# PSUM operands for VectorE's two-tensor products, and a GpSimd pause ahead of the loop, in an attention-gate and mixture-of-experts kernel

## The diff under test

Scores of batch 0 are read from PSUM by the adjacency, which no longer waits for a copy. For later batches tanh and 1+tanh are written to a PSUM bank, and the residual's base is written to PSUM for all batches. For expert chunks the silu is written in place over gate in PSUM; VectorE multiplies it by c, and then multiplies that by up (before: silu times up, then times c). The first addition to the residual moves from the adjacency (slot 5) to the start of `finish_x2` (slot 7), and the base from slot 3 to slot 6. GpSimd makes five pieces of `w_lo`, waits until `y` of batch 0 is done, and then makes the other two of its early seven. The tail's down product with `w_lo` takes all 128 rows, after the low part of h is there.

```diff
--- before.py
+++ after.py
@@ -65,6 +65,7 @@
 WCOLS = PIECE * (len(PIECES) - 1) + 512
 RING = 5
 EARLY = 7
+QUIET = 5
 
 
 WARM_LOAD, WARM_COPY, WARM_TOPK, WARM_Y = 7, 3, 7, 12
@@ -201,9 +202,17 @@
                 return (misc_ps, down_ps[1])[r][:, 0:NTOK]
             return later_sim_bank(b)[:, r * NTOK:(r + 1) * NTOK]
 
-        def batches_of_sim(b):
-
-            return b + 2
+        def th1_of(b, r):
+
+            return th1[:, r, :] if b == 0 else th_ps[:, r * NTOK:(r + 1) * NTOK]
+
+        def base_bank(b):
+
+            return gate_ps[1] if b == 0 else th_ps
+
+        def adjT_bank(b):
+
+            return up_ps[0] if b == 0 else misc_ps
 
         def yT_bank(b, k):
 
@@ -216,12 +225,9 @@
         def qk_bank(b):
             return (up_ps[1], gate_ps[0], gate_ps[1], up_ps[0])[b]
 
-        def hidden_made(eng, s):
-
-            if C_SLOT <= s % SLOTS < PAIRS:
-                eng.wait_ge(hid_done, s // SLOTS * C_SLOTS + s % SLOTS - C_SLOT + 1)
-            else:
-                eng.wait_ge(t2_done, s + 1)
+        def shared_cols(m):
+
+            return min(max(SH_CH - 2 * m, 0), 2) * NTOK
 
         def low_made(eng, s):
 
@@ -285,7 +291,7 @@
                 for c in range(2):
                     pe.wait_ge(adj_done, 2 * b + c + 1)
                     for r in range(2):
-                        last = pe.transpose(misc_ps[:, r * NTOK + c * P:r * NTOK + (c + 1) * P],
+                        last = pe.transpose(adjT_bank(b)[:, r * NTOK + c * P:r * NTOK + (c + 1) * P],
                                             adj[:, c, r * P:(r + 1) * P], ident)
                 last.then_inc(adjT_ready, 1)
 
@@ -362,12 +368,11 @@
                 if m == PAIRS:
 
                     col = wd_at(CHUNKS)[1]
-                    for n, (rows, w) in enumerate(((slice(P - TAIL, P), w_lo), (slice(0, P), w_hi))):
-                        if n == 1:
-                            low_made(pe, s)
+                    low_made(pe, s)
+                    for w in (w_hi, w_lo):
                         for r in range(2):
-                            last = pe.matmul(down_ps[1][:, r * D:(r + 1) * D], h_hi[rows, s % 3, r * P:(r + 1) * P],
-                                             w[rows, col:col + D], start=False, stop=(n == 1), skip_group_check=True)
+                            last = pe.matmul(down_ps[1][:, r * D:(r + 1) * D], h_hi[:, s % 3, r * P:(r + 1) * P],
+                                             w[:, col:col + D], start=False, stop=(w is w_lo), skip_group_check=True)
                     last.then_inc(down_done, 1)
                     return
 
@@ -406,8 +411,8 @@
             transpose_adj(0)
             keep_warm(WARM_Y)
             pe.wait_ge(x2_done, 1)
+            pe.wait_ge(sim_copied, NB - 1)
             transpose_y(0)
-            pe.wait_ge(sim_copied, batches_of_sim(NB - 1))
             for s in range(NSLOT):
                 g, m = s // SLOTS, s % SLOTS
                 gate_up(s, between={0: lambda: logits(g), 1: lambda: transpose_comb(g)}.get(m))
@@ -436,28 +441,35 @@
                 act.activation(kT[:, b * NTOK:(b + 1) * NTOK], qk_bank(b)[DC:2 * DC, 0:NTOK], ACT.Copy).then_inc(k_copied, 1)
 
             def copy_sim(b):
+                act.wait_ge(sim_ready, 2 * b + 2)
+                act.activation(sim[:, b - 1, :, :], later_sim_bank(b)[:, :], ACT.Copy).then_inc(sim_copied, 1)
+
+            def tanh_sim(b):
+
                 if b == 0:
                     for r in range(2):
                         act.wait_ge(topk_step, 3 + r)
-                        act.activation(sim[:, 0, r, :], sim_bank(0, r), ACT.Copy).then_inc(sim_copied, 1)
+                        act.activation(th1[:, r, :], sim_bank(0, r), ACT.Tanh, scale=1.0 / 32).then_inc(tanh_done, 1)
+                    act.wait_ge(tanh_done, 2)
+                    act.activation(th1[:, :, :], th1[:, :, :], ACT.Copy, bias=1.0).then_inc(th1_done, 1)
+                    return
+                act.wait_ge(sim_copied, b)
+                if b >= 2:
+                    act.wait_ge(x2a_done, b)
+                act.activation(th_ps[:, :], sim[:, b - 1, :, :], ACT.Tanh, scale=1.0 / 32).then_inc(tanh_done, 1)
+                act.wait_ge(tanh_done, b + 2)
+                act.activation(th_ps[:, :], th_ps[:, :], ACT.Copy, bias=1.0).then_inc(th1_done, 1)
+
+            def residual_base(b):
+
+                act.wait_ge(ln1_done, b + 1)
+                if b == 0:
+                    act.wait_ge(q_copied, 3)
+                    act.wait_ge(k_copied, 3)
                 else:
-                    act.wait_ge(sim_ready, 2 * b + 2)
-                    act.activation(sim[:, b, :, :], later_sim_bank(b)[:, :], ACT.Copy).then_inc(sim_copied, 1)
-
-            def tanh_sim(b):
-
-                act.wait_ge(sim_copied, batches_of_sim(b))
-                if b >= 1:
-                    act.wait_ge(adj_done, 2 * b)
-                act.activation(th1[:, :, :], sim[:, b, :, :], ACT.Tanh, scale=1.0 / 32).then_inc(tanh_done, 1)
-                act.wait_ge(tanh_done, b + 1)
-                act.activation(th1[:, :, :], th1[:, :, :], ACT.Copy, bias=1.0).then_inc(th1_done, 1)
-
-            def residual_base(b):
-
-                act.wait_ge(ln1_done, b + 1)
-                for r in range(2):
-                    act.activation(xs[:, 2 * b + r, :], xs[:, 2 * b + r, :], ACT.Identity,
+                    act.wait_ge(adj_done, 2 * (b + 1))
+                for r in range(2):
+                    act.activation(base_bank(b)[:, r * D:(r + 1) * D], xs[:, 2 * b + r, :], ACT.Identity,
                                    bias=ln1[:, b, 3, r:r + 1], scale=ln1[:, b, 2, r:r + 1]).then_inc(base_done, 1)
 
             def split_y(b):
@@ -476,17 +488,24 @@
                 act.activation(cT[:, :], misc_ps[0:E, 0:NTOK], ACT.Copy).then_inc(cT_copied, 1)
 
             def silu(s):
+
+                m = s % SLOTS
                 act.wait_ge(gu_ready, s + 1)
                 if s >= 2:
                     act.wait_ge(t2_done, s - 1)
-                if s % SLOTS < PAIRS:
-                    act.activation(silu_sb[:, s % 2, :], gate_ps[s % 2][:, :], ACT.Silu).then_inc(silu_done, 1)
+                if m < PAIRS:
+                    shared = shared_cols(m)
+                    if shared < 512:
+                        last = act.activation(gate_ps[s % 2][:, shared:], gate_ps[s % 2][:, shared:], ACT.Silu)
+                    if shared > 0:
+                        last = act.activation(silu_sb[:, s % 2, 0:shared], gate_ps[s % 2][:, 0:shared], ACT.Silu)
+                    last.then_inc(silu_done, 1)
                 else:
                     act.activation(silu_sb[P - TAIL:P, s % 2, 0:NTOK], gate_ps[s % 2][0:TAIL, 0:NTOK],
                                    ACT.Silu).then_inc(silu_done, 1)
 
             def hidden_hi(s):
-                hidden_made(act, s)
+                act.wait_ge(t2_done, s + 1)
                 if s >= 3:
                     act.wait_ge(down_done, s - 2)
                 rows, cols = (slice(0, P), 512) if s % SLOTS < PAIRS else (slice(P - TAIL, P), NTOK)
@@ -500,7 +519,6 @@
             act.activation(tscal[:, 2:3], scal_sb[:, 2:3], ACT.Tanh, scale=0.5).then_inc(tscal_done, 1)
             copy_q(0)
             weights_hi(0)
-            copy_sim(0)
             tanh_sim(0)
             for n in range(1, EARLY):
                 weights_hi(n)
@@ -524,7 +542,7 @@
                 silu(s)
                 if g == 0 and EARLY + m < len(PIECES):
                     weights_hi(EARLY + m)
-                if m == 3 and g + 1 < NB:
+                if m == 6 and g + 1 < NB:
                     residual_base(g + 1)
                 if m == 8 and g + 1 < NB:
                     split_y(g + 1)
@@ -584,18 +602,20 @@
                     dve.wait_ge(adjT_ready, b)
                 for r in range(2):
                     dve.wait_ge(topk_step, (b + 1) * (4 * ROUNDS - 2) - 1 + r)
-                    dve.scalar_tensor_tensor(adj[:, r, :], sim[:, b, r, :], top8[:, r, kth:kth + 1], th1[:, r, :],
+                    scores = sim_bank(0, r) if b == 0 else sim[:, b - 1, r, :]
+                    dve.scalar_tensor_tensor(adj[:, r, :], scores, top8[:, r, kth:kth + 1], th1_of(b, r),
                                              ALU.is_ge, ALU.mult).then_inc(adj_done, 1)
+
+            def finish_x2(b):
+
+                xb = xs[:, 2 * b:2 * b + 2, :]
                 dve.wait_ge(adj_done, 2 * (b + 1))
                 dve.wait_ge(base_done, 2 * (b + 1))
-                xb = xs[:, 2 * b:2 * b + 2, :]
-                dve.scalar_tensor_tensor(xb, adj[:, :, :], c_adj, xb, ALU.mult, ALU.add).then_inc(x2a_done, 1)
-
-            def finish_x2(b):
-                xb = xs[:, 2 * b:2 * b + 2, :]
+                dve.scalar_tensor_tensor(xb, adj[:, :, :], c_adj, base_bank(b)[:, :].rearrange("p (r n) -> p r n", r=2),
+                                         ALU.mult, ALU.add).then_inc(x2a_done, 1)
                 dve.wait_ge(x2a_done, b + 1)
```

(74 more changed lines are left out.)

## What the kernel has to compute

```python
sim = einsum(Q, K) / 16                       # 256x256 per batch
kth = top_k(sim, 76)[-1]                      # per row
A = sigmoid(sim) * (sim >= kth); A = (A + A.T) / 2
x = x + tanh(g_xattn) * ((1 - gamma) * layernorm(x) + gamma * A)
y = layernorm(x)
h = silu(y @ w_gate[e]) * (y @ w_up[e])       # every expert e
moe = sum_e combine[e] * (h @ w_down[e])      # combine: top 2 of softmax(y @ gate_w)
shared = (silu(y @ sw_gate) * (y @ sw_up)) @ sw_down
x = x + tanh(g_ffn) * (moe + shared * sigmoid(y @ shared_gate_w))
```

## The kernel as it stood

| what | value |
|---|---|
| median of 3 runs | 191.37 us (189.72 to 192.32) |
| profiled execution, its own time | 191.69 us |
| its span | 189.9 us |
| TensorE (PE) busy | 174.8 us (92%) |
| VectorE (DVE) busy | 146.2 us (77%) |
| GpSimd (POOL) busy | 84.5 us (44%) |
| ScalarE (ACT) busy | 73.5 us (39%) |
| mean granted TensorE clock | 0.928 |
| the same, 25 to 29 us | 0.50 |
| the same, 62 to 63 us | 1.00 |
| the same, 64 to 66 us | 0.50 |
| the same, 66 to 71 us | 0.57 |
| the same, 71 to 76 us | 1.00 |

### One profiled run, no edit

One profiled execution on the slowest core, in us unless ns is written; L12 is line 12 of the kernel. 1 busy time (PEld: TensorE's weight loads), 2 busy tenths in 40 slices (PEclk: granted clock), 3 DMA queues, 4 the chain that ended last, 5 costly groups with the idle time before them and its releaser, 6 DMA issues.

```text
span 189.9 us, 3590 instructions
## 1 busy us (share of the span) xinstructions
PE 174.8 (92%) x1317; PEld 160.0 (84%) x1317; DVE 146.2 (77%) x432; ACT 73.5 (39%) x130; POOL 84.5 (44%) x88
## 2 busy tenths in 40 slices
PE   7599576999998499999999999999999999999993
PEld 2175133999898499999999999999999999999992
DVE  0899998889997988979988899799796744332243
ACT  3699403474345025432333263331423333233240
POOL 2598938087667842046025421450434222223330
PEclk9955559999999659999999999999999999999999
DMA  5997762122000000021000000400000004000001
GB/s 153 317 400 230 217 199 70 44 26 57 3 0 2 0 7 0 0 34 52 0 3 0 2 3 0 81 6 0 0 5 0 0 0 86 0 0 5 0 0 55
DMA packets 4881, 9.77 MB, mean 51 GB/s; under 512 B 480, under 2 KB 3120, under 8 KB 4864
## 3 DMA queue, kind: packets, MB, share of 16 engines
q1 hardware_dynamic: 4816, 9.47, 17.1%
q0 software_dynamic: 48, 0.08, 0.1%
HBM read 7.98 MB, written 1.05 MB: 48 GB/s over the span
## 4 chain that ended last, share of the span: by engine, by line
PE 71%; DVE 23%; issue 2%; ACT 1%; POOL 1%; DVEq 0%; ACTq 0%
PE gate L342 22%; PE up L342 20%; PE down L381 20%; DVE work L576 6%; DVE top L572 6%; DVE adj L587 4%; DVE h L684 3%; PE gate L390 2%; PE down L369 2%; DVE h L672 2%; DVE y L608 1%; PE misc L296 1%; PE misc L312 1%; PE misc L288 1%; PE misc L310 1%
## 5 line engine op out<-in xcount | busy, mean ns | idle before, releaser
L787 POOL TENSOR_TENSOR h_lo<-h,h_hi 128x512 fp32r<-128x512 f32 x32 | 41.5, 1297 | 89.3 <-ACT h_hi L493 89.3
L493 ACT ACTIVATE h_hi<-h 128x512 fp32r<-128x512 f32 (+1 forms) x36 | 21.9, 608 | 56.7 <-DVE h L684 48.7
L672 DVE TENSOR_TENSOR h<-silu_sb,up 128x512 f32<-128x512 f32 x32 | 21.8, 681 | 25.2 <-ACT silu_sb L483 25.2
L342 PE MATMUL gate<-yT_hi,w_hi 128*128 128x256 f32 x136 | 36.6, 292 | 1.2 <-issue 0.8
L342 PE MATMUL gate<-yT_hi,w_lo 128*128 128x256 f32 x136 | 35.2, 282 | 0.0
L342 PE MATMUL up<-yT_hi,w_lo 128*128 128x256 f32 x128 | 33.0, 282 | 0.0
L342 PE MATMUL up<-yT_hi,w_hi 128*128 128x256 f32 x128 | 33.0, 282 | 0.0
L381 PE MATMUL down<-w_hi,h_hi 128*128 128x256 f32 x128 | 31.9, 283 | 0.0
L381 PE MATMUL down<-w_lo,h_hi 128*128 128x256 f32 x128 | 31.7, 281 | 0.0
L782 POOL TENSOR_TENSOR w_lo<-raw,w_hi 128x1024 fp32r<-128x1024 f32 (+1 forms) x13 | 30.4, 2347 | 0.8 <-ACT w_hi L429 0.8
L483 ACT ACTIVATE silu_sb<-gate 128x512 f32<-128x512 f32 x32 | 19.0, 593 | 24.6 <-PE up L342 24.6
(11 more groups left out here) (116 smaller groups left out, 260.8 us busy)
## 6 DMA issues: line engine op xcount, KB each, us to landing
raw<-wpack SPq DMA_DIRECT2D x12, 512.0 KB, 4.4
xs<-x SPq DMA_DIRECT2D x4, 256.0 KB, 8.0
out<-xs SPq DMA_DIRECT2D x8, 128.0 KB, 2.2
c_sb<-cT SPq DMA_DIRECT2D x4, 128.0 KB
raw<-wpack SPq DMA_DIRECT2D x1, 256.0 KB, 2.6
qk_sb<-qk_in SPq DMA_DIRECT2D x1, 192.0 KB, 6.9
qk_sb<-qk_in SPq DMA_DIRECT2D x1, 96.0 KB, 2.4
const_sb<-const POOLq DMA_DIRECT2D x1, 80.0 KB, 3.5
```

The source lines that it names most:

```text
L342: last = pe.matmul(dst[s % 2][:, q * NTOK:(q + 1) * NTOK], w[:, wk], y_part[:, g, k * NTOK:(k + 1) * NTOK], start=(y_part is yT_hi and k = ...
L493: act.activation(h_hi[rows, s % 3, 0:cols], h32[rows, s % 2, 0:cols], ACT.Copy).then_inc(hhi_done, 1)
L672: dve.tensor_tensor(h, silu_sb[rows, s % 2, 0:cols], up[s % 2][rows, 0:cols], ALU.mult).then_inc(t2_done, 1)
L787: pool.tensor_tensor(h_lo[:, s % 3, :], h32[:, s % 2, :], h_hi[:, s % 3, :].bitcast(F32), ALU.subtract).then_inc(hlo_done, 1)
```

## Measured

The kernel now needs 5.9% less time.

| | before | after |
|---|---|---|
| median | 191.5 us (4 runs, 189.72 to 192.32) | 179.97 us (4 runs, 179.79 to 180.14) |
| span of the profiled execution | 189.9 us | 178.1 us |
| first gate matmul of the loop | 32.28 us | 27.28 us |
| mean granted TensorE clock | 0.928 | 0.977 |

The ratio is 0.941, with a 95% interval of 0.9343 to 0.9477: faster by 5.9%.

What follows compares the result with a forecast made beforehand. TensorE was taken to bound the loop, but not the way in or one place in the first batch. Savings of 4.1, 2.9 and 2.7 us make 9.7, less 0.5 for new waits: 191.4 - 9.2 = 182.2 us, between 179.6 and 187.0.

Steps and rivals of the forecast that it cites:

- the 0.5 held in reserve: Whole kernel: 0.5 us taken off the summed saving of 9.7 us, for new small waits.
- The way in: Ahead of the loop: adjacency saves 3.2 us and y, during GpSimd's pause, 1.9; 4.1 of these 5.1 counted.
- the 1 us held back for the warm-up matmuls: Ahead of the loop: only 4.1 of 5.1 us counted, since the transposes may now wait for the warm-up matmuls.
- The first batch's slots: First batch in the loop: TensorE's waits for VectorE's late adjacency, 2.9 us, and the half-speed clock afterwards, 2.7, both go.
- 2.9 us of waits for the adjacency's transposes: First batch: late adjacency keeps TensorE idle for 2.25 and 0.69 us ahead of its transposes; this goes.
- 2.7 at half clock: First batch, after the wait: granted clock 0.50 until about 70.5 us, 5.4 us at half speed, worth 2.7; this goes.
- a PSUM operand escapes the block: First batch's slots: silu times up, up in PSUM, takes 0.67 us beside GpSimd; the all-SBUF product with c takes 2.22.
- save nothing: Later batches: they have no TensorE waits, so the change gains nothing there.
- The feared 0.5 us in every expert slot: Strongest way to slower: TensorE waits about 0.5 us in each of 24 expert slots, 12 us return, time about 194.
- has the same number of matmuls: Tail: the number of matmuls stays the same; no saving was counted for it.

## Afterwards

### Why the prediction was right, and where its steps were off

The forecast was 182.2 us, between 179.6 and 187.0; measured were 179.97, near the low end. The main cause is what it named: VectorE operations with all tensors in SBUF stood still while GpSimd subtracted, and the change frees them, ahead of the loop by 5.0 us and in the first-batch stretch (from the loop's first matmul to the transposes of the next batch's y) by 6.5 us. With all these tensors back in SBUF and without GpSimd's pause, but with the new order of VectorE's work and the new tail, the kernel took 187.55 us, against 190.87 for the kernel before in the same session. So order and tail are worth 3.3 us, and placements and pause together 7.6 (187.55 to 179.97, in two sessions).

By the spans the gain was 11.8 us and the forecast 9.2. The change brought 0.9 us more than forecast ahead of the loop, 0.9 more in the first batch, and 0.6 from the transposes of the last batch's y to the end; the 0.5 held in reserve was not needed, and the two batches between cost 0.4.

- **The way in: mechanism right, size off.** Forecast 4.1 us, measured 5.0 (loop start 32.28 to 27.28). The adjacency fell from 4.17 to 0.86 us and the operation that makes y from 2.74 to 0.73. With the attention tiles (scores of batch 0, 1+tanh and the base of the residual) and the silu in SBUF and no pause, the loop started at 32.26 again. Either measure covers the adjacency, but of the two only the pause saves y: with the pause and the attention tiles in SBUF the start was 27.53, with the tiles in PSUM and no pause 29.52. The step that failed is the 1 us held back for the warm-up matmuls. The transposes of y started 0.56 us after y did, both in the changed kernel, where the warm-up matmuls took 2.75 us at a granted clock of 1.00, and with the attention tiles in SBUF, where they took 3.93 us, at 0.50 until 25 us.
- **The first batch's slots: the losses were named, but one was put down to the wrong edit.** Forecast were 2.9 us of waits for the adjacency's transposes and 2.7 at half clock, 5.6; measured 6.5. The difference is 3.0 instead of 2.7 for the rest, and a wait of 0.76 us earlier in the same stretch, which fell to 0.16. The forecast left that wait out; it came behind a half-width product with c that was held too (1.99 us instead of 0.43). The step "a PSUM operand escapes the block" holds for the adjacency: 0.87 us beside a piece of w_lo, against 3.98 from SBUF. For the product with c, the order did most of the work in this stretch. With the silu in SBUF and c still first, the product took 0.68 us beside the piece and the stretch was 34.5 us; with up first and c second, as before, c was held 2.2 to 2.3 us and the stretch was 37.1. So the new order of the products, unpriced in the prediction, is worth 2.6 us of the stretch, and PSUM for the silu 0.8 (34.5 to 33.6).
- **Over the whole kernel it is the other way round.** The same two steps bring 0.7 us for the order (182.32 to 181.61, which is within the spread; 1.0 by the spans) and 1.6 for PSUM (181.61 to 179.97). In the second and the third batch an all-SBUF product with c, though it came first, stood still under a subtraction of h_lo (1.40 us instead of 0.69), and the batch took 37.4 us instead of 37.1. How the held product reaches TensorE in those batches stays open.
- **With the attention tiles in SBUF the order is worth more.** With all tiles in SBUF and no pause, but c first, the stretch was 35.5 us; with up first and the pause, and tiles and silu in SBUF, it was 40.6, near the 40.2 of the kernel before. These 5 us are not the order's alone, since the two variants also differ in the pause.
- **Two losses had to meet.** The late c product uses up VectorE's margin, and the late adjacency then makes TensorE wait. Up first alone made the stretch 3.5 us longer and the attention tiles in SBUF alone 1.4, and neither lowered the clock in it; together they cost 7.0, with 2.93 us of waiting and the granted clock at 0.50, one of TensorE's two levels (1.2 GHz), until about 65 us.
- **Later batches "save nothing": right within half a us.** The two batches between the first and the last cost 0.37 us more (37.09 and 37.12 against 36.96 and 36.88). Gate and up banks are now released after both products: TensorE waited twice 0.3 us for the second product. With the old order and release they took 36.75 and 36.57. The feared 0.5 us in every expert slot, which would have made 194 us, did not appear: TensorE waited in two slots only.
- **The tail "has the same number of matmuls": a miss.** It does, but the four took 0.86 us with two of them over 64 rows and take 0.48 over 128. Put back alone, the half-row form cost 0.9 us (180.85 against 179.97; 0.7 by the spans).

The Trainium skill, "SBUF — State Buffer", section "Who interferes with whom", says that a VectorE instruction with two SBUF inputs contends with a GpSimd instruction that reads SBUF, and that one with at most one SBUF input, outside the two-port modes, does not. The adjacency agrees with both: 3.98 us from SBUF, 0.87 with one tensor in PSUM, each beside a piece. The operation that makes y reads one SBUF tensor and was held all the same (2.74 us against 0.73); no run here varies its form, so why stays open.

The same section of the Trainium skill says that issue order decides who is blocked. The traces show both outcomes: 2.22 us for a VectorE product that started 0.7 us into a piece, and 2.97 instead of 2.41 us for the piece where the two starts are 0.03 us apart. In that pair GpSimd's start is recorded first, so at this distance the recorded starts do not tell the order.

The Trainium skill, "TensorEngine Tiling (Array Packing)", section "Key Properties", says that changing the tiling mode drains TensorE. That the 0.38 us per tail is such a drain is argued from the sizes (64 and 128 rows) and was not isolated.

### What to carry to other kernels

Look for VectorE operations whose mean is far above their minimum, and check whether they end together with a GpSimd instruction. Two remedies freed them here wherever they were used: one tensor in PSUM, or GpSimd silent for the stretch. A third, moving the all-SBUF operation so that it does not start inside GpSimd's, helped only where the new start fell right: 2.6 us in the first batch, of which 1.6 were lost in the next two. So judge an order by the whole kernel and not by one stretch. Price a held operation through every queue behind it: here a late product reached TensorE by way of GpSimd's backlog and a tiny rstd at its end, and two delays that cost 3.5 and 1.4 us alone cost 7.0 together, with a granted clock of 0.50 behind the wait.

### What the runs showed of the hardware that was not expected

- Two instructions recorded 0.03 us apart, GpSimd's first, can still go VectorE's way: with the silu in SBUF and c first, the product took 0.68 us and the piece 2.97 instead of 2.41.
- A column operand in SBUF did not count as a second tensor for the adjacency: it takes its threshold as a column of SBUF beside scores in SBUF and 1+tanh in PSUM, and was not held (0.86 us for two, under a piece of 2.85). Two SBUF tensors are not needed for a hold either: y, made from one tensor and two columns, all in SBUF, was held (2.74 us for two, 0.73 with GpSimd silent).
- MAX8 and MATCH_REPLACE8, which read one SBUF tensor and write SBUF all through GpSimd's pieces, kept a mean of 413 and 408 ns in the kernel before; the longest of those 72 and 64 took 424 and 416.
- A few matmuls over 64 rows between others over 128 lengthen their neighbours too: with the tail's half-row form put back, the 128-row pair behind them had a median of 332 ns instead of 281.
